# Edge attention over a sorted graph: a deeper software pipeline, packed slots, paired counting and a short first chunk

## The edit

- The turn is one step deeper. Scores of v-1 are split and turned, the maxima and running maxima are of v-2 (were v-1), shift, exponential and sums of v-3 (were v-2), accumulation of v-4 (was v-3), storing of finished buckets of v-5 (was v-4). TensorE turns the scores of v-1 between the one-hots' two halves instead of right after `hidden_of(v, 0)`; the one-hots are made two turns ahead. `got` has 6 buffers instead of 5, `onehot` and `onehot_T` 5 instead of 3, `masked` 4, `score_T` 2.
- ScalarE stores the accumulators last in its turn. The slots of four tiles come packed base 34 in one number: 2 register loads a turn with 6 remainders and 6 quotients, in place of 8 loads.
- The buckets are counted in pairs: 13 passes over 128x416 float32 and eight smaller operations, in place of 25 passes over bfloat16; the one-hot of the buckets is made in every chunk.
- The first chunk has 4 columns, the second 12, the others 16. GpSimd writes the padding and clears the accumulators, which VectorE did before. The layer norm and the maps come one chunk later.
- In the last stage `mix_states(n - 2)` stands ahead of `gates_from(n)`.

```diff
+CUTS = (0, 4) + tuple(range(SPAN, COLS + 1, SPAN))
+CHUNKS = len(CUTS) - 1
+TWOS = (HI + 1) // 2
+ODD = 512.0
-GOTS = 5
-TURNED = 3
-FIRST_PIECE = 2 * OCT
+GOTS = 6
+TURNED = 5
+MASKS = 4
+FIRST_PIECE = 3 * OCT
-COLUMNS_AT = 2
+COLUMNS_AT = 3
...
-        score_T_at = banks[6][0:PARTS * OCT, 0:P // 2].bitcast(BF16)
+        score_T_at = banks[1][0:PARTS * OCT, 384:384 + P // 2].bitcast(BF16)
...
         @block.gpsimd
+            g.memset(pad_rows[:, :, C_LOCAL].bitcast(F32), -1.0).then_inc(pad_rows_ready, 1)
+            g.memset(pad_rows[:, :, C_DST], 0).then_inc(pad_rows_ready, 1)
+            g.memset(pad_rows[:, :, 0:C_LOCAL], 0).then_inc(pad_rows_ready, 1)
+            g.memset(accs[:, :, :], 0.0).then_inc(accs_cleared, 1)
...
         @block.scalar
             def keep_accs(i):
-                at = [act.value_load(slot_of[0:1, i * OCT + k:i * OCT + k + 1], min_val=0, max_val=SLOTS - 1)
-                      for k in range(OCT)]
+                at = []
+                for q in range(2):
+                    four = act.value_load(slot_fours[0:1, 2 * i + q:2 * i + q + 1], min_val=0,
+                                          max_val=SLOT_BASE ** QUAD - 1)
+                    for _ in range(QUAD - 1):
+                        at.append(four % SLOT_BASE)
+                        four = four // SLOT_BASE
+                    at.append(four)
             def turn(v):
-                if 0 <= v - 1 < TURNS:
+                last, before, third = 0 <= v - 1 < TURNS, 0 <= v - 2 < TURNS, 0 <= v - 3 < TURNS
+                if last:
                     score_high_of(v - 1)
-                if 0 <= v - 2 < TURNS:
-                    power_of(v - 2)
+                if third:
+                    power_of(v - 3)
...
-                if 0 <= v - 1 < TURNS:
+                if last:
                     score_mid_of(v - 1)
-                    keep_score_T(v - 1)
-                    keep_onehot_f(v - 1)
-                if 0 <= v - 4 < TURNS:
-                    keep_accs(v - 4)
                 if v + 1 < TURNS:
                     keep_turned(v + 1, 0)
                     keep_turned(v + 1, 1)
-                if 0 <= v - 1 < TURNS:
-                    run_high_of(v - 1)
-                    fade_of(v - 1)
-                    run_mid_of(v - 1)
+                if last:
+                    keep_score_T(v - 1)
+                if before:
+                    keep_onehot_f(v - 2)
+                    run_high_of(v - 2)
+                    fade_of(v - 2)
+                    run_mid_of(v - 2)
+                if 0 <= v - 5 < TURNS:
+                    keep_accs(v - 5)
...
         @block.tensor
             def turn(v):
                 if now:
                     hidden_of(v, 0)
-                if before:
-                    shift_edges(v - 2)
-                if last:
-                    turn_scores(v - 1)
+                if third:
+                    shift_edges(v - 3)
                 if now:
                     hidden_of(v, 1)
-                if last:
-                    spread_scores(v - 1, 0)
-                    spread_scores(v - 1, 1)
+                if v + 1 < TURNS:
+                    turn_tiles(v + 1, 0)
                 if now:
                     hidden_of(v, 2)
+                if last:
+                    turn_scores(v - 1)
                 if v + 1 < TURNS:
-                    turn_tiles(v + 1)
+                    turn_tiles(v + 1, 1)
+                if before:
+                    spread_scores(v - 2, 0)
+                    spread_scores(v - 2, 1)
                 if now:
                     hidden_of(v, 3)
-                if before:
-                    sum_tiles(v - 2)
+                if third:
+                    sum_tiles(v - 3)
...
         @block.vector
-            v.memset(accs[:, :, :], 0.0)
-            v.memset(pad_rows[:, :, :], 0).then_inc(cleared, 1)
-            dve.wait_ge(cleared, 1)
-            v.memset(pad_rows[:, :, C_LOCAL].bitcast(F32), -1.0).then_inc(pad_rows_ready, 1)
...
-            for b in range(HI):
-                ins = v.tensor_scalar(own[:, :, b, :], hi_v, float(b), 0.0, ALU.is_equal, ALU.add,
-                                      accum_out=cnt[:, b:b + 1])
+            for j in range(TWOS):
+                st.mark(v.scalar_tensor_tensor(out=picked[:, j, :], in0=two[:, :], scalar=float(j), in1=weight[:, :],
+                                               op0=ALU.is_equal, op1=ALU.mult, accum_out=two_cnt[:, j:j + 1]))
...
             def positions(c):
+                st.link(v.tensor_tensor(grid(own[:, 0:m]), const("iota")[:, 0:HI].unsqueeze(2).broadcast_to((P, HI, n)),
+                                        hi[:, span(c)].unsqueeze(1).broadcast_to((P, HI, n)), ALU.is_equal))
...
             def turn(v):
...
-                if last:
-                    find_tops(v - 1, 1)
-                    find_runs(v - 1)
+                if before:
+                    find_tops(v - 2, 1)
+                    find_runs(v - 2)
                 if now:
                     score_tiles(v, 2)
-                if last:
-                    find_fade(v - 1)
-                    split_run(v - 1)
+                if before:
+                    find_fade(v - 2)
+                    split_run(v - 2)
                 if now:
                     add_hidden(v, 3)
-                if last:
-                    split_run_last(v - 1)
+                    score_tiles(v, 3)
+                if before:
+                    split_run_last(v - 2)
                 if now:
-                    score_tiles(v, 3)
                     mask_scores(v)
...
             for n in range(UNITS + 2):
+                if n >= 2:
+                    mix_states(n - 2)
                 if n < UNITS:
                     gates_from(n)
                 if 0 <= n - 1 < UNITS:
                     new_from(n - 1)
-                if n >= 2:
-                    mix_states(n - 2)
```

More of the change, by code:

```diff
@@ L51 @@
 PAIR_BASE = 32
-SLOTS = HI + 1 + OCT
+SLOT_BASE = HI + 1 + OCT
 MAGIC = 12582912.0
@@ L141, in gnn_kernel @@
         hi = eb("hi", [P, COLS])
-        hi_b = eb("hi_b", [P, COLS], BF16)
-        own = eb("own", [P, CHUNKS, HI, SPAN], BF16)
+        two = eb("two", [P, COLS])
+        weight = eb("weight", [P, COLS])
+        picked = eb("picked", [P, TWOS, COLS], BF16)
+        two_cnt = eb("two_cnt", [P, TWOS])
+        odd_cnt = eb("odd_cnt", [P, TWOS])
+        own = eb("own", [P, HI * SPAN], BF16)
         cnt = eb("cnt", [P, HI])
@@ L150, in gnn_kernel @@
         run_s = eb("run_s", [P, 1 + HI * SPAN])
-        at_all = eb("at_all", [P, HI, SPAN])
-        at_own = eb("at_own", [P, HI, SPAN])
+        at_all = eb("at_all", [P, HI * SPAN])
+        at_own = eb("at_own", [P, HI * SPAN])
         place = eb("place", [P, SPAN])
@@ L199, in gnn_kernel @@
         score = mb("score", [P, OCT])
-        masked = [mb(f"masked{par}", [P, OCT]) for par in range(2)]
+        masked = [mb(f"masked{s}", [P, OCT]) for s in range(MASKS)]
         score_rest = mb("score_rest", [P, OCT])
         score_parts = mb("score_parts", [P, PARTS, OCT], BF16)
-        score_T = mb("score_T", [PARTS * OCT, P], BF16)
+        score_T = [mb(f"score_T{par}", [PARTS * OCT, P], BF16) for par in range(2)]
         tops = mb("tops", [LO, OCT])
@@ L287, in span, with size @@
         def span(c):
-            return slice(c * SPAN, (c + 1) * SPAN)
+            return slice(CUTS[c], CUTS[c + 1])
+        def size(c):
+            return CUTS[c + 1] - CUTS[c]
         def edge_piece(c):
-            return next(n for n, end in enumerate(EDGE_PIECES) if (c + 1) * SPAN <= end)
+            return next(n for n, end in enumerate(EDGE_PIECES) if CUTS[c + 1] <= end)
         def columns_of(c):
@@ L305, in scatters @@
         def scatters(s, c):
-            return 16 * SPAN * len([k for k in range(c) if k % PAYS == s])
+            return 16 * sum(size(k) for k in range(c) if k % PAYS == s)
         def unit(u):
@@ L406, in _ @@
                 pool.nop(nofuse=True)
-                for k in range(SPAN):
-                    lanes = SPARE if c * SPAN + k == FULL else P
+                for k in range(size(c)):
+                    lanes = SPARE if CUTS[c] + k == FULL else P
                     g.indirect_dma_start(
                         sorted_rows,
-                        bass.IndirectOffsetOnAxis(ap=addr[0:lanes, c * SPAN + k:c * SPAN + k + 1], axis=0),
+                        bass.IndirectOffsetOnAxis(ap=addr[0:lanes, CUTS[c] + k:CUTS[c] + k + 1], axis=0),
                         pay[s][0:lanes, k, :], None).then_inc(scattered[s], 16)
@@ L515, in keep_score_T @@
                 act.wait_ge(score_turned, i + 1)
[L516 to L518 removed]
+                if i >= 2:
+                    act.wait_ge(spread_ps, (i - 1) * 2)
+                s_.activation(score_T[i % 2][:, :], score_T_at, ACT.Copy).then_inc(score_T_kept, 1)
             def run_high_of(i):
@@ L567, in turn @@
                     keep_turned(v + 1, 1)
```

(136 more changed lines are left out.)

62 lines of the change are left out of this document (28 added, 34 removed).

## The computation

```python
h = relu(layernorm(x))                       # 3125 nodes x 64
# 53125 edges (src, dst), 16 attributes each
feat   = concat([h[src], edge_attr, h[dst]], axis=1)          # 144
hid    = relu(feat @ W_att1.T + b_att1)                       # 144
scores = (hid @ W_att2.T + b_att2)[:, 0]
m      = segment_max(scores, src)
e      = exp(scores - m[src])
alpha  = e / segment_sum(e, src)[src]
msg    = segment_sum(alpha[:, None] * (h @ W_lin.T + b_lin)[dst], src)
# a GRU cell of h and msg: r, z = sigmoid, n = tanh, new_h = (1 - z) * n + z * msg
out    = x + where(degree(src) > 0, new_h, h)
```

## Where the time went without the edit

| what | before |
|---|---|
| time, median of 3 | 1302.39 us |
| the profiled execution: time, span | 1306.51 us, 1304.7 us |
| busy: TensorE / VectorE / ScalarE / GpSimd | 650.9 / 738.5 / 351.3 / 872.4 us |
| first and last scatter by the chain of waits | 30.66 and 570.93 us |
| gathers, GpSimd (440) | 448.4 us busy, mean 1019 ns; before them 182.4 us idle, 136.4 of it issue |
| 700 to 1230 us: VectorE busy, mean granted TensorE clock | 430.20 us, 0.75 |
| 800 to 900 us: VectorE busy, granted clock | 84.01 us, 0.78 |
| 1260 to 1305 us: granted clock | 0.50 |

### Its profile

One profiled execution on the slowest core, in us unless ns is written; L12 is line 12 of the kernel. 1 busy time (PEld: TensorE's weight loads), 2 busy tenths in 40 slices (PEclk: granted clock), 3 DMA queues, 4 the chain that ended last, 5 costly groups with the idle time before them and its releaser, 6 DMA issues.

```text
span 1304.7 us, 21792 instructions
## 1 busy us (share of the span) xinstructions
PE 650.9 (50%) x5439; PEld 538.1 (41%) x5439; DVE 738.5 (57%) x2939; ACT 351.3 (27%) x1388; POOL 872.4 (67%) x868
## 2 busy tenths in 40 slices
PE   0222121110000000016888888888888888888865
PEld 0100000000000000015777777777777777777753
DVE  8853232322212212005878888888887878788735
ACT  0221111110000000002344444444444434444332
POOL 0777777777777777767777777677677667666001
PEclk9999999999999999997868678777777777777765
DMA  8211010101000000038556555555555455457100
GB/s 285 94 42 33 23 37 17 43 10 43 11 10 11 11 10 11 10 92 304 159 145 167 158 159 158 137 152 157 155 158 153 130 152 158 130 150 141 41 1 25
DMA packets 105335, 126.58 MB, mean 97 GB/s; under 512 B 21294, under 2 KB 88844, under 8 KB 103802
## 3 DMA queue, kind: packets, MB, share of 16 engines
q1 hardware_dynamic: 70490, 69.82, 17.9%
q0 software_dynamic: 34432, 52.44, 16.4%
q10 hardware_dynamic: 288, 2.93, 0.6%
HBM read 107.55 MB, written 17.55 MB: 96 GB/s over the span
## 4 chain that ended last, share of the span: by engine, by line
POOL 32%; PE 29%; issue 15%; DVE 11%; ACTq 5%; ACT 5%; DMA 2%; SPq 1%; DVEq 0%; POOLq 0%
POOL sorted_rows L409 32%; PE psum L667 6%; PE psum L670 6%; PE psum L710 5%; ACTq L543 5%; PE psum L690 3%; PE psum L686 2%; PE psum L648 2%; PE psum L757 2%; DVE hidden L969 1%; DVE weighed L976 1%; ACT onehot_T L491 1%; ACT accs L549 1%; PE psum L651 1%; DVE own L794 1%
## 5 line engine op out<-in xcount | busy, mean ns | idle before, releaser
L423 POOL DMA_INDIRECT got<-dst_table,entries x440 | 448.4, 1019 | 182.4 <-issue 136.4
L409 POOL DMA_INDIRECT sorted_rows<-pay,addr x416 | 415.9, 1000 | 156.7 <-issue 126.5
L648 PE MATMUL psum<-ident_b,onehot 128*126 128x128 bf16 x440 | 64.3, 297 | 286.5 <-DVE onehot L959 286.4
L667 PE MATMUL psum<-window,onehot_T 125*128 125x144 bf16 x1320 | 197.0, 271 | 14.5 <-DMA window<-src_table 7.6
L670 PE MATMUL psum<-edge_w,feat_T 100*128 100x144 bf16 x1320 | 198.2, 272 | 0.0
L648 PEld LDWEIGHTS psum<-ident_b,onehot 128*126 128x126 bf16 x440 | 56.1, 212 | 288.2 <-DVE onehot L959 288.2
L969 DVE TENSOR_TENSOR hidden<-psum,got 128x288 f32<-128x288 f32 x220 | 99.7, 453 | 97.1 <-PE psum L670 78.6
L830 DVE TENSOR_TENSOR edge_rest<-edges,pay 128x256 f32<-128x256 f32 x26 | 11.0, 424 | 249.4 <-ACT pay L449 249.4
L636 PE MATMUL psum<-wp,hcT 65*128 65x480 f32 x50 | 48.5, 1073 | 180.1 <-ACT hcT L462 180.1
L667 PEld LDWEIGHTS psum<-window,onehot_T 125*128 125x128 bf16 x1320 | 122.1, 119 | 26.9 <-issue 8.2
L670 PEld LDWEIGHTS psum<-edge_w,feat_T 100*128 100x128 bf16 x1320 | 132.2, 122 | 0.0
(11 more groups left out here) (175 smaller groups left out, 996.6 us busy)
## 6 DMA issues: line engine op xcount, KB each, us to landing
window<-src_table SPq DMA_DIRECT2D x440, 108.0 KB
got<-dst_table,entries POOLq DMA_INDIRECT x440
sorted_rows<-pay,addr POOLq DMA_INDIRECT x416, 2.1
entries<-sorted_rows SPq DMA_DIRECT2D x4, 1378.0 KB, 10.9
sorted_rows<-pad_rows SPq DMA_DIRECT2D x2, 1430.0 KB, 12.1
sorted_rows<-pad_rows ACTq DMA_DIRECT2D x2, 1430.0 KB, 12.3
src_table<-tab_split SPq DMA_DIRECT2D x5, 540.0 KB
dst_table<-tab_dst SPq DMA_DIRECT2D x5, 507.8 KB
```

The source lines that it names most:

```text
L409: g.indirect_dma_start(sorted_rows, bass.IndirectOffsetOnAxis(ap=addr[0:lanes, c * SPAN + k:c * SPAN + k + 1], axis=0), pay[s][0:lanes, k, ...
L423: g.indirect_dma_start(got[s][:, k, :], None, dst_table, bass.IndirectOffsetOnAxis(ap=entries[:, i * OCT + k, C_DST:C_DST + 1].bitcast(U32 ...
L648: t.transpose(onehot_ps[q][:, k % QUAD, :], onehot[i % TURNED][:, k, :], ident_b[:, :])
L667: t.matmul(o, onehot_T[i % TURNED][0:LO, k, :], window[par][0:LO, k, part * H1:(part + 1) * H1], start=(part == 0), stop=False)
```

## Expected

GpSimd's issue was taken to bound the scatter phase and its gathers, 10.6 us a turn, to be the main stage's floor. The sum was 1302 - 7 (start) - 16 (main stage) - 11 (end) = 1268 us, range 1236 to 1300.

## Measured

Run time went down by 3.6%.

The changed kernel takes 1254.41 us (median of 4 runs, 1254.04 to 1261.24), the kernel before 1303.84 us beside it. The ratio is 0.9636, with a 95% interval of 0.9607 to 0.9665: 49 us less, where 1268 us was forecast, with a range of 1236 to 1300.

A forecast was written before the change was run, and what follows sets the result against it.

The forecast's parts named there:

- the term for the main stage: Main stage: extra lag removes TensorE's wait and shortens VectorE's, less a new wait; net 0.3 us a turn, 16 us over 55.
- the saved loads: At the end: eight register loads a turn at 0.53 us spacing become two; against one more drain turn saves about 6 us.
- one more turn of lag: Main stage: takes away TensorE's 1.5 us a turn wait for split scores, should shorten VectorE's 1.2 us for the hidden layer.
- A new wait of 1 to 1.7 us a turn: Main stage: ScalarE's late loads, divisions and stores, about 3.4 us, against VectorE's 1.9 us of other work before the score split.
- The strongest way to the other side: Main stage: late stores hold VectorE, TensorE stays at half clock; turn 12.1 us, kernel 1317 us; slower overall given 0.11.
- The gathers' floor: Main stage: GpSimd's eight gathers at 1.019 + 0.31 us each bound a turn at 10.6 us; turn near 10.7 gives 1240 us.
- The start: Before the main stage: first scatter and whole scatter phase, bound by GpSimd's issue, some 7 us earlier.
- Counting: Start, VectorE's chain: 12.76 us becomes 13 passes at 0.6 us each plus small operations, about 2 us less.
- The memsets: Start: padding and clearing memsets leave VectorE's chain ahead of the first scatter, pad_rows alone 2.44 us.
- The short first chunk: Start: the 4-column chunk saves about 2 us more before the first scatter.
- The drain: End of the turns: two register loads a turn instead of eight, against one more drain turn, save about 6 us.
- the gates' order: Last stage: new order lets TensorE start the next 3.76 us unit earlier, about 5 us.

## Review

### Why the prediction was right in direction and range, and where a step failed

The kernel became faster, 1303.8 to 1254.4 us, and the forecast of 1268 us with a range of 1236 to 1300 held. The sum forecast 34 us where the medians differ by 49 and the spans by 52.5. The step that failed is the term for the main stage, its 55 turns of eight tiles: 16 us were forecast for it, by a deeper pipeline, and 39.7 us came: 3.2 with the start and the last stage changed alone, 22.6 by the packing of the slots, and 13.9 by the deeper pipeline, which the start, the drain and the last stage gave back nearly whole.

- **The main cause.** After each turn ScalarE stores eight tiles' sums, each at a slot whose number it first reads from memory into a register. Each of these loads holds its queue for 0.53 us, 4.2 us a turn, and nothing behind it gets on. With the numbers of four slots packed into one there are two loads. With only the start and the last stage changed the kernel took 1288.7 us; with packed slots besides, and the pipeline as deep as before, 1256.3 us. The 32 us between them are the whole rest of the gain: the full change is at 0.9636 of the kernel before and this one at 0.9625, with intervals that overlap almost wholly. The Trainium skill, Perfetto Trace Analysis, section Sequencer Loop, describes an engine's sequencer that reads its instructions in a loop, pushes engine instructions into a queue and carries out control instructions itself. The traces agree: with the stores at one place, 4.18 us idle ahead of them with eight loads, 1.01 us with two.
- **The step that failed.** The forecast took from the trace that ScalarE's stores wait 3.3 us a turn for VectorE's accumulation, read that as a wait for data, and gave the saved loads 6 us, in the drain alone (the stretch in which the last turns in flight are finished). The wait was for the loads: 8 x 0.53 us, less the 1 us in which the engine still finished a copy. The data had been finished 10.9 us earlier on average. The same queue had 5% of the chain on the page before (ACTq), some 65 us, too much for a drain of 27 us; that row was there to be weighed. The turn was taken to gain 0.3 us and gained 0.71: 0.04 without either step, 0.59 by the packing alone (11.72 to 11.14) and 0.09 with the deeper pipeline on top. The turn before was put at 11.5 us, from 26 turns counted in 300 us; the first additions of the turns in that stretch stand 11.70 us apart.
- **The deeper pipeline.** The forecast let one more turn of lag pay for the turn, by the 1.5 us that TensorE waits for the split scores. This wait did fall, from 39.7 us in 26 turns to 11.8 in 27. But as the change is built, the lag adds nothing that can be measured to the packing: on top of packed slots it made the 55 turns 13.9 us shorter (617.7 to 603.8 us), and the start, the drain and the last stage 12.2 us longer. What it is worth hangs on where ScalarE stores the sums. Times in us, all with the start and the last stage changed:

| | eight loads | two loads |
|---|---|---|
| lag as before, stores ahead of the turned one-hots | 1288.7 | 1256.3 |
| deeper, stores ahead of the turned one-hots | 1264.0 | 1226.6 |
| deeper, stores last in the turn (the change has this with two loads) | 1406.1 | 1254.4 |

With the stores ahead of the one-hots the two steps add up nearly: the packing brings 32 or 37 us, the lag 25 or 30. The stores' place at the end of the turn costs 28 us with two loads (31 by the two ratios, as the kernels ran beside different runs of the kernel before) and 142 with eight.

- **What was given back.** A new wait of 1 to 1.7 us a turn for ScalarE's late stores was forecast; it is 1.2 us, 32.5 us in 27 turns. The mechanism was right, the size in part by luck: loads, divisions and stores were put at 3.4 us and took 2.5 (906.72 to 909.22 us), and VectorE's work beside them at 1.9 us, where in that turn it had 1.4. With fixed slots, without loads and divisions, the wait is gone, at 1224.9 us. With eight loads at that place the kernel took 1406.1 us, so in this order the packing is worth 152 us. The strongest way to the other side that was named, ScalarE's late stores holding VectorE until the kernel takes 1317 us, is what happens without the packing, and more.
- **The floor.** The gathers' floor was put at 10.6 us a turn, and a turn near it (10.7) at 1240 us for the kernel. The two kernels without the new wait have turns of 10.49 and 10.52 us, with the gathers at 1.006 + 0.303 and 1.011 + 0.305 us, and end at 1226.6 and 1224.9.
- **The start.** 7 us were forecast: the first scatter came 7.4 us earlier (30.66 to 23.22), the last one 8.0 (572.2 to 564.2), and 6.3 reached the first turn. The total hid two misses that offset each other. Counting, with the four operations of 0.38 to 0.59 us that were put ahead of it, gained 3.8 us and not 2 (8.81 to 22.02 before, 7.26 to 16.63 after). The memsets gained 1.5 us and not the 3 that were left for them in the sum: the work on the sources begins at 5.62 instead of 7.17 us. The short first chunk gained the 2 us forecast.
- **The drain.** 6 us were forecast for it, net of one more drain turn, and nothing came. The packing alone gave 7 us (26.4 to 19.2), but the deeper pipeline with the stores last took 8 back (19.2 to 27.5); with the stores early it took 6.
- **The last stage.** 5 us were forecast for the gates' order and the stage became 6.7 us shorter. That agrees with three parts, each seen between two kernels. At the same granted clock of 0.50 (1.2 GHz, half of the full one) the new order gave 4.8 us (45.3 to 40.5). At a clock of 0.69, in the kernel with packed slots and the lag as before, the stage took 35.4 us, another 5.1 less; its products take less time each (0.44 us in the change instead of 0.65). And every kernel with the deeper pipeline takes 3.2 us more, 43.7 us at 0.50 and 38.6 at 0.71: GpSimd's closing DRAIN instruction, the last work before the end, takes 6.98 us in them and 3.71 us without the lag (3.93 in the kernel before). Which of the lag's edits lengthens it is open.

The clock of the main stage rose from 0.76 to 0.82 (750 to 1050 us). It was 0.76 too in the kernel with packed slots and the lag as before, which is as fast, so the gain doesn't need the higher clock.

### What to carry to other kernels

Count what an engine's queue does besides its instructions: a register load of 0.53 us is dearer than the 0.24 us store that it steers, and in the rows of waits it shows only as idle time with another engine's name or with "issue" (in the chain it has a row of its own, ACTq here). Several small numbers in one word cost one load. When a pipeline is made deeper, look at which engine's filler work now stands between two links of the new cycle, and put it where that engine waits anyway. And before an idle time is called a wait for data, see in the timeline when the data were finished.

### What the runs showed of the hardware

- A register load takes a slot of 0.53 us in ScalarE's queue: 1.06 us stand ahead of the stores with two loads, 4.18 us with eight. The six remainders and six quotients take about 0.3 us together, and they stand between the stores and not ahead of them: eight stores take 1.53 us with the divisions, 1.29 us with eight loaded slots and 1.27 us with fixed slots.
- VectorE's first cast, 128x416, took 0.38 us before and 2.31 us after. The timelines of the kernel after, 1 to 9.5 us on VectorE:

```profile
3.27 2.31 DVE L809 CAST nodef<-src_i 128x416 f32<-128x416 int32 x1 [1.98 <-DMA src_i<-in_src_dram]
```

and 0 to 9 us on GpSimd:

```profile
1.08 2.40 POOL L415 MEMSET pad_rows<- 128x2640 int32 x1
3.41 1.94 POOL L416 MEMSET accs<- 125x2210 f32 x1
```

The cast ends at 5.58 us, just after GpSimd's second memset at 5.35. In the kernel with the stores early the cast got ahead of that memset, and the next operation of VectorE, 0.38 us otherwise, stood still in its place (VectorE's timeline, then GpSimd's):

```profile
3.29 0.42 DVE L809 CAST nodef<-src_i 128x416 f32<-128x416 int32 x1 [1.99 <-DMA src_i<-in_src_dram]
3.74 2.07 DVE L810 TENSOR_SCALAR lo<-nodef 128x416 f32<-128x416 f32 x1
3.42 2.17 POOL L416 MEMSET accs<- 125x2210 f32 x1
```

The Trainium skill, SBUF — State Buffer, section SBUF: two separate sides, says that VectorE and GpSimd share a pair of ports under an exclusive lock, which a GpSimd operation takes, and a VectorE operation in a mode that uses both of its ports; the one that comes second waits for the whole instruction of the first. The times agree in both orders: whichever VectorE operation meets the memset ends some 0.2 us after it, and where the cast was first, the memset took 2.17 us instead of 1.94. Which mode the cast ran in no run shows.

- Moving 4.5 us of memsets to GpSimd therefore did not win 4.5 us. VectorE's first cast could start 3.5 us earlier (6.77 to 3.27), as the sources land at 3.25 us, and one stalled operation gave 1.9 us of them back. It does so in either order: the first scatter starts at 23.22 us where the cast was stalled and at 23.04 where the next operation was.
